# When SyncE issues its loads: in one run at the start, or behind the jobs that TensorE finishes

### What does this kernel compute?

```python
xn = layernorm(x)                               # x: [8, 2048, 512] f32
q, k, v = split(xn @ Wqkv.T + bqkv)             # 16 heads of 32
q, k = elu(q * scale) + 1, elu(k * scale) + 1
denom = clip(sum_d(q * cumsum_t(k)), 1e-3)      # per head
att = (q * cumsum_t(k * v * scale) / denom) @ Wproj.T + bproj
x_prev = shift_by_one_token(xn)
xr, xk = mu_r * xn + (1 - mu_r) * x_prev, mu_k * xn + (1 - mu_k) * x_prev
ffn = sigmoid(xr @ W_r.T) * (square(relu(xk @ W_k.T)) @ W_v.T)
out = x + att + ffn
```

### What was edited?

Weight blocks 10 to 27 become batches of their own. SyncE no longer issues all loads at once: a new helper, `behind_job(g, n)`, makes it wait until TensorE has finished job n of group g. Blocks 10 to 12 are issued behind jobs 3 to 5, 13 to 15 behind jobs 6 to 8 together with the token tiles 0 to 2 of group 1, 16 and 17 behind job 9, tile 3 behind job 10, 18 behind job 11, and 19 to 27 behind jobs 12 to 16. The residual's x comes in four pieces with a semaphore each, and after the rows and the transposed x instead of before them.

```diff
--- before.py
+++ after.py
@@ -43,7 +43,7 @@
 
 ROOT_HALF = math.sqrt(0.5)
 
-W_BATCHES = [(0, 1), (1, 2), (2, 3), (3, 4), (4, 8), (8, 12), (12, 16), (16, 22), (22, 28)]
+W_BATCHES = [(0, 1), (1, 2), (2, 3), (3, 4), (4, 8), (8, 10)] + [(n, n + 1) for n in range(10, 28)]
 
 W_LO_POOL = [0, 1, 2, 3, 4, 5, 7, 8, 10, 11, 12, 13, 14, 15, 19, 21, 23, 25, 27]
 W_LO_DVE = [n for n in range(NJ) if n not in W_LO_POOL]
@@ -142,7 +142,7 @@
         q_act, q_done, carry_done, qk_done, num_done = sem("q_act"), sem("q_done"), sem("carry_done"), sem("qk_done"), sem("num_done")
         den_done, rden_done, rden_T = sem("den_done"), sem("rden_done"), sem("rden_T")
         y_done, y_hi_done, y_lo_done = sem("y_done"), sem("y_hi_done"), sem("y_lo_done")
-        tanh_done, mix_done, x_loaded = sem("tanh_done"), sem("mix_done"), sem("x_loaded")
+        tanh_done, mix_done, x_loaded = sem("tanh_done"), sem("mix_done"), [sem(f"x_loaded{e}") for e in range(CB)]
         sum_done, res_done, out_stored = sem("sum_done"), sem("res_done"), sem("out_stored")
 
 
@@ -211,13 +211,13 @@
             def load_tile(g, t):
                 sp.dma_start(res[:, t], tok_rows[g][:, t]).then_inc(tok_loaded[t], 16)
 
-            def load_tokens(g):
-                if g > 1:
-                    sp.wait_ge(out_stored, 16 * CB * (g - 1))
-                elif g == 1:
-                    sp.wait_ge(tile_T, TILES)
-                for t in range(TILES):
-                    load_tile(g, t)
+            def behind_job(g, n):
+
+                m, e = JOBS[n]
+                sp.wait_ge(mm[m], CB * g + e + 1)
+
+            def load_x(g, e):
+                sp.dma_start(res[:, e], x_t[g][:, e]).then_inc(x_loaded[e], 16)
 
             def load_xt(g, half):
                 sp.dma_start(xn[:, 2 * half:2 * half + 2, PAD:PAD + G], x_t[g][:, 2 * half:2 * half + 2]).then_inc(xt_loaded[half], 16)
@@ -235,17 +235,38 @@
             load_tile(0, 3)
             sp.dma_start(vecs[:], vectors).then_inc(vec_loaded, 16)
             load_weights(3)
-            for b in range(4, len(W_BATCHES)):
-                load_weights(b)
+            load_weights(4)
+            load_weights(5)
+            for n in range(3, 6):
+                behind_job(0, n)
+                load_weights(w_batch(n + 7))
+
+            sp.wait_ge(tile_T, TILES)
+            for n in range(6, 9):
+                behind_job(0, n)
+                load_weights(w_batch(n + 7))
+                load_tile(1, n - 6)
+            behind_job(0, 9)
+            load_weights(w_batch(16))
+            load_weights(w_batch(17))
+            behind_job(0, 10)
+            load_tile(1, 3)
+            behind_job(0, 11)
+            load_weights(w_batch(18))
+            for n in range(12, 16):
+                behind_job(0, n)
+                load_weights(w_batch(2 * n - 5))
+                load_weights(w_batch(2 * n - 4))
+            behind_job(0, 16)
+            load_weights(w_batch(27))
 
             for g in range(GROUPS):
-                if g < LAST:
-                    load_tokens(g + 1)
-
-                    sp.wait_ge(stats_done, TILES * (g + 2))
-                else:
+                if 0 < g < LAST:
                     sp.wait_ge(out_stored, 16 * CB * g)
-                sp.dma_start(res[:], x_t[g]).then_inc(x_loaded, 16)
+                    for t in range(TILES):
+                        if t > 0:
+                            behind_job(g, t - 1)
+                        load_tile(g + 1, t)
                 if g < LAST:
 
                     sp.wait_ge(stat_T, g + 1)
@@ -255,11 +276,23 @@
                     sp.wait_ge(rows_stored, 16 * (P // HEAD) * (g + 1))
                     if g > 0:
                         sp.wait_ge(xn_done, CB * (g + 1))
+                        behind_job(g, 9)
                     sp.dma_start(rows[:].rearrange("p s g -> p (s g)"),
                                  stat_rows[g + 1:g + 2].rearrange("a r k -> a (r k)").broadcast_to([P, 2 * G])).then_inc(rows_loaded, 16)
                     sp.wait_ge(edge_done, g + 2)
                     load_xt(g + 1, 0)
                     load_xt(g + 1, 1)
+
+                    sp.wait_ge(stats_done, TILES * (g + 2))
+                    for e in range(CB):
+                        behind_job(g, (21 if g == 0 else 14) + e)
+                        load_x(g, e)
+                else:
+                    sp.wait_ge(out_stored, 16 * CB * g)
+                    for e in range(CB):
+                        if e > 0:
+                            behind_job(g, e - 1)
+                        load_x(g, e)
                 for e in range(CB if g < LAST else CB - 1):
                     sp.wait_ge(res_done, CB * g + e + 1)
                     sp.dma_start(out_t[g][e], res[:, e]).then_inc(out_stored, 16)
@@ -329,7 +362,7 @@
                 minus_hi(y_hi_lo[:, 1, e], kv(e), y_hi_lo[:, 0, e]).then_inc(y_lo_done, 1)
 
             def add_x(g, e):
-                pool.wait_ge(x_loaded, 16 * (g + 1))
+                pool.wait_ge(x_loaded[e], 16 * (g + 1))
                 pool.wait_ge(mix_done, CB * g + e + 1)
                 pool.tensor_tensor(res[:, e], res[:, e], ex_of("r", e), ALU.add).then_inc(sum_done, 1)
 
```

### What does the profiler show before the change?

One profiled execution on the slowest core, in us unless ns is written; L12 is line 12 of the kernel. 1 busy time (PEld: TensorE's weight loads), 2 busy tenths in 40 slices (PEclk: granted clock), 3 DMA queues, 4 the chain that ended last, 5 costly groups with the idle time before them and its releaser, 6 DMA issues.

```text
span 318.7 us, 3985 instructions; the slowest of 8 cores (317.8 to 318.7 us)
## 1 busy us (share of the span) xinstructions
PE 313.9 (99%) x1427; PEld 261.4 (82%) x1427; DVE 199.7 (63%) x295; ACT 171.1 (54%) x279; POOL 197.6 (62%) x180
## 2 busy tenths in 40 slices
PE   8999999999999999999999999999999999999996
PEld 6898888888888888888888888888888888888885
DVE  4749987999455947795215785687423574775022
ACT  2699988665524697428114479544602459832100
POOL 3759999999943497356921189654870338747310
PEclk9999999999999999999999999999999999999999
DMA  6999131500115060400024042050025000000002
GB/s 182 310 293 344 61 97 39 176 24 0 66 70 130 2 194 4 119 15 0 35 99 132 2 127 71 0 134 1 1 88 169 8 1 2 0 0 0 2 33 99
DMA packets 11475, 24.92 MB, mean 78 GB/s; under 512 B 1216, under 2 KB 1472, under 8 KB 10944
## 3 DMA queue, kind: packets, MB, share of 16 engines
q1 hardware_dynamic: 11456, 24.67, 24.9%
HBM read 20.46 MB, written 4.21 MB: 77 GB/s over the span
## 4 chain that ended last, share of the span: by engine, by line
PE 98%; DVE 0%; ACT 0%; issue 0%
PE psum L964 30%; PE psum L963 30%; PE psum L965 30%; PE psum L985 4%; PE psum L970 2%; PE psum L979 1%; PE psum L1052 0%; PE psum L1051 0%; PE psum L1050 0%; ACT pair_hi L444 0%; DVE ka_hi L809 0%; DVE res L932 0%
## 5 line engine op out<-in xcount | busy, mean ns | idle before, releaser
L963 PE MATMUL psum<-pair_hi,w_hi 128*128 128x512 f32 x304 | 118.3, 389 | 0.0
L964 PE MATMUL psum<-pair_lo,w_hi 128*128 128x512 f32 x304 | 118.3, 389 | 0.0
L965 PE MATMUL psum<-pair_hi,w_lo 128*128 128x512 f32 x304 | 118.3, 389 | 0.0
L963 PEld LDWEIGHTS psum<-pair_hi,w_hi 128*128 128x128 f32 x304 | 57.1, 188 | 12.1 <-POOL pair_lo L276 0.2
L965 PEld LDWEIGHTS psum<-pair_hi,w_lo 128*128 128x128 f32 x304 | 57.1, 188 | 11.9
L964 PEld LDWEIGHTS psum<-pair_lo,w_hi 128*128 128x128 f32 x304 | 57.1, 188 | 11.7
L523 ACT ACTIVATE ex<-psum,vecs 128x512 f32<-128x512 f32 x32 | 24.8, 774 | 55.1 <-PE psum L965 55.1
L276 POOL TENSOR_TENSOR pair_lo<-pair_raw,pair_hi 128x512 fp32r<-128x512 f32 x32 | 41.3, 1313 | 7.7 <-ACT pair_hi L444 7.7
L775 DVE TENSOR_TENSOR_SCAN y_raw<-ones,carry,psum 128x512 f32<-128x512 f32 x32 | 39.2, 1268 | 0.6
L755 DVE SCALAR_TENSOR_TENSOR pair_raw<-xn,vecs,psum 128x512 f32<-128x512 f32 x32 | 23.6, 744 | 20.0 <-ACT psum L469 9.3
L324 POOL TENSOR_TENSOR y_raw<-y_raw,qq 128x512 f32<-128x512 f32 x16 | 21.0, 1314 | 20.4 <-DVE qq L782 19.4
(11 more groups left out here) (78 smaller groups left out, 491.1 us busy)
## 6 DMA issues: line engine op xcount, KB each, us to landing
res<-x_tok SPq DMA_DIRECT2D x16, 256.0 KB, 4.6
res<-x_t SPq DMA_DIRECT2D x4, 1024.0 KB, 5.7
out_t<-res SPq DMA_DIRECT2D x15, 256.0 KB, 2.1
w_raw<-weights SPq DMA_DIRECT2D x3, 1024.0 KB, 12.8
w_raw<-weights SPq DMA_DIRECT2D x2, 1536.0 KB, 21.1
xn<-x_t SPq DMA_DIRECT2D x6, 512.0 KB, 6.2
rows<-stat_rows SPq DMA_DIRECT2D x3, 512.0 KB, 5.0
w_raw<-weights SPq DMA_DIRECT2D x4, 256.0 KB, 5.9
```

The lines of the kernel that those rows point to most:

```text
L963: pe.matmul(to, w_hi[:, n, c], hi[:, c], start=(c == 0), stop=False)
L964: pe.matmul(to, w_hi[:, n, c], lo[:, c], start=False, stop=False)
L965: return pe.matmul(to, w_lo[:, n, c], hi[:, c], start=False, stop=(c == CB - 1))
```

### How long did it take before?

| | before |
|---|---|
| median of 3 runs | 320.88 us (320.47 lowest) |
| profiled execution, span of the slowest core | 318.7 us |
| spans of the 8 cores | 317.8 to 318.7 us |
| granted TensorE clock | 0.999 to 1.000 |
| PE busy | 313.9 us (99%) |
| DVE / ACT / POOL busy | 199.7 / 171.1 / 197.6 us |
| share of the chain that ended last | PE 98% |

### What happened to the run time?

About level: a run takes 0.28% more time than it did.

The changed kernel takes 321.77 us (median of 10 runs, 321.1 lowest) where the kernel before takes 320.86 us: ratio 1.0028, 95% interval 1.0017 to 1.0038. It is about 0.9 us slower. Three of the ten runs of each kernel took 341 to 342 us at a lower granted clock; the medians are over all ten, the ratio is of the other seven alone.

A forecast was written before the change was run, and what follows sets the result against it. TensorE was taken to bound the kernel from job 4 on. A gap of 0.5 us in job 16, with nothing gained back, was added to the kernel before, for 321.5 us, range 320.1 to 324.0.

The forecast's parts named there:

- What bounds the kernel, and that nothing could be gained: From job 4 on TensorE runs a matmul every 0.227 us, full DMA queue or not; the change gains almost nothing.
- the one that was forecast: Wait in job 16, the first to read the receptance pair: GpSimd ends pair_lo about 0.5 us later, without slack.
- The place and the chain: Blocks 16 and 17 land late, ScalarE rounds them and xr_high late, GpSimd ends pair_lo late, job 16 waits 0.5 us.
- ScalarE's lateness: ScalarE waits some 3 us for block 17 after shorter waits; xr_high moves by 3 to 3.5 us.
- the fourth xr_high: Last xr_high before job 16: ended at 51.97 us, forecast near 55.4 us, where GpSimd needed it at 55.0 us.
- later stages keep microseconds of slack: After job 16 nothing more is lost; the residual's pieces land before GpSimd adds them.
- the residual's x: Example for slack in later stages: its pieces were to land before GpSimd adds them, at no cost.

### Why was the prediction right, and where it missed?

**What bounds the kernel, and that nothing could be gained.** The forecast said that TensorE runs back to back from job 4 on, a matmul every 0.227 us whatever the DMA queue does, so that the change could only open a gap. That held: outside the waits the distances between jobs are the same in both kernels to a few hundredths of a microsecond (35.4 and 19.05 us), at a granted clock of 1.0.

**The main cause.** The loss of 0.9 us comes from weight blocks that SyncE now issues late, behind jobs that TensorE has to finish first. With the blocks back in their old batches at the start, and everything else of the change kept, the kernel took 320.64 us, ratio 1.0004 (0.9996 to 1.0013); with the blocks alone spread, 321.57 us, ratio 1.0045; with blocks 16 and 17 one job later than in the change, 324.22 us, ratio 1.0106. With the two blocks one job earlier it took 321.05 us, ratio 1.0018. The larger of the two waits that they cause is the one that was forecast. Blocks 16 and 17 are issued when job 9 ends, at 38.35 us on the slowest core, and land at 43.46 us; ScalarE begins to round them at 43.48 us instead of 39.5 us, and what stands behind in its order is up to 3.9 us late. That is xr_high, ScalarE's rounding of the operand of job 16 in four quarters, from which GpSimd makes pair_lo. In the kernel before, GpSimd had 2.8 us between the end of the third xr_high and its own turn (50.89 and 53.72 us on its slowest core). The rest, 3.9 - 2.8 = 1.1 us, is a gap in job 16; three of eight cores have one.

**The place and the chain were right, the size was not.** The forecast had block 17 at about 43.3 us, the last xr_high ending near 55.4 us and a gap of 0.5 us. Measured on core 4, the slowest: 43.46 us, 55.9 us and 1.1 us. The mis-sized term was ScalarE's lateness, put at 3 to 3.5 us and measured at up to 3.9 us; its own numbers, 43.3 us for block 17 and 39.7 us for ScalarE's turn before, already give 3.6 us. It was also held against the fourth xr_high, where the third is the tighter one. And it took one core for all: five cores had no gap, and the time is that of the slowest of eight.

**The step that failed.** The forecast said that later stages keep microseconds of slack. That was false at job 24, the first job of the last projection, for which VectorE has to make w_lo of its weight block. In the kernel before, this ended 1.25 to 1.5 us before the job began (at 74.69 us for 76.05 us on core 4). In the changed kernel five cores wait there for 0.1 to 0.3 us, and in two ways.

On the three slowest cores it is the same lateness once more. VectorE works on xr in turns with ScalarE and gets it just as late, but TensorE is put off only by its gap of 0.9 to 1.1 us; VectorE shows no idle time from 55.4 us on, ends w_lo 24 at 77.51 us on core 4, and job 24, due at 77.36 us, starts at 77.61 us. With blocks 16 and 17 one job later, all eight cores lost 0.24 to 0.31 us there, also those that had the rows of mean and rstd early (64.6 us). The two waits on core 4, 1.1 and 0.25 us, are the whole difference between the slowest cores of the two profiles, 320.0 us against 318.7 us.

The other way goes over these rows, which ScalarE reads before it rounds blocks 22 to 27. On two of the five cores VectorE waited 0.47 and 0.70 us for ScalarE there; these are not the slowest. Alone it shows with blocks 10 to 17 at the start and the last blocks as in the change: job 16 had no gap, the wait at job 24 was up to 1.5 us, and the ratio 1.0027. There SyncE issued block 27, behind job 16, ahead of the store of the statistics, and the store, with three blocks just ahead of it, took 4.4 us on the slowest core where it took 2.2 to 2.7 us before; the rows came at 68.7 us, and VectorE waited 3.15 us for ScalarE behind them. With the last blocks issued before job 15 as well, both waits were gone (ratio 1.0007, 0.9993 to 1.0022). The forecast had looked at the residual's x, and neither at VectorE nor at what SyncE does before the rows.

**How much of the number was luck.** The forecast loss was 0.6 us, the measured one 0.9 us. The gap on the slowest core was twice the forecast one, and a second wait stood behind it that the forecast had at nothing; the total of 321.5 us is near 321.77 us because both are small beside the whole, and not because the terms were right.

**Why a wait of SyncE moves loads that have nothing to do with it.** The waits of SyncE in the changed kernel on its slowest core (waiter, what it waited for, us in total, times, longest):

```profile
SPq L227 <- PE psum L998: 23.8, 11, 3.0
...
SPq L227 <- PE psum L1018: 15.2, 1, 15.2
```

The two rows at L227 are the issue of weights behind jobs; whatever follows in SyncE's order stands still with it. The Trainium skill, "DMA: Bandwidth & Descriptors", section "Anatomy of one DMA — SWDGE (gpsimd) path", says that DMA engines do not wait on semaphores, and that a wait happens on the issuing sequencer before dispatch. The trace agrees: 39 us of waits for TensorE stand in SyncE's own row.

### What carries over to other kernels?

Before a load is tied to another engine's progress, take the reader's time for it from the trace, subtract the landing time of the slowest core and not the median, and compare with the issue. Where TensorE is 99% busy, as here before the change, a later load can only lose. Follow the lateness into every engine that takes its work from the late one: VectorE carried the lateness of job 16 on to job 24. And list all that stands behind the new wait in the issuer's order: with blocks 10 to 17 at the start, a store of a few KB behind the last weight block still cost up to 1.5 us of TensorE.

### What did the runs show of the hardware?

The same 256 KB loads, issued at the same point by all eight cores, did not land alike: in the changed kernel ScalarE began to round blocks 16 and 17 at 40.51 us on core 3 (issued at 37.90 us) and at 43.48 us on core 4 (issued at 38.35 us). The median from issue to landing was 3.7 us, and 5.1 us for the pair on core 4. The fit in the Trainium skill, "DMA: Bandwidth & Descriptors", section "Anatomy of one DMA — SWDGE (gpsimd) path", 2.0 us plus bytes over 436e3, made for DMAs issued by GpSimd, would give 2.6 us for 256 KB as an estimate; here, with other loads beside it and issued by SyncE, it took longer, and the measured time counts.

Chips differed more than kernels. On two of the five used for the experiments the kernel before took 331.4 and 331.8 us instead of 320.6 to 321.0 us, at a granted clock below 1.0 on every core, and none of the three kernels run there showed a wait of TensorE's weight loads between 23 and 90 us.
